# A vision tower with routed experts: one block, rotation by SBUF copies, values through DRAM, two queues for the last loads

### What does this kernel compute?

```python
h = patches @ W.T + b + pos_embd                      # 64 x 36 x 768 -> 64 x 36 x 256
h = layernorm(h + windowed_attention(h) @ Wo)         # 16 heads of 16
# feed-forward layer
a = rmsnorm(h, ln1_w)
q, k, v = a @ wq, a @ wk, a @ wv                      # 16 query heads, 8 key and value heads
q, k = q * cos + rot_half(q) * sin, k * cos + rot_half(k) * sin
x = h + causal_attention(q, repeat(k, 2), repeat(v, 2)) @ wo
g = rmsnorm(x, ln2_w)
topv, topi = top_k(softmax(g @ router_w), 2)
moe = sum over the two experts of weight * ((silu(g @ w_gate) * (g @ w_up)) @ w_down)   # width 896
out = layernorm(h + (x + moe))
```

### Which lines change?

There are six parts. The two blocks become one, so that each engine goes on from its attention part to its expert part by its own waits. The rotation of queries and keys is no matmul with a permutation matrix any more: four DMA copies inside SBUF swap quarters of 32 partitions (the weights' columns are ordered to fit, and the sign is in the sine table), and VectorE's arithmetic for it stands behind the second selection instead of ahead of the router's top-2. TensorE's embedding no longer waits for the rotated queries. The values are spread by one store to DRAM and three loads instead of nine SBUF copies. At the block change, ScalarE splits the first expert in two parts and zeroes the tails that GpSimd did, between them. The last loads go over two queues, GpSimd's and SyncE's, with four buffers instead of three.

```diff
-YRING = 3
+YRING = 4
-        with nc.Block() as block:              # attention; every engine's function is now
+        def attention_sp(sp): ...              # called first in the one block that is left
 
-                def spread_v(l):
-                    for h in range(3):
-                        for b in range(IPG):
-                            sp.dma_start(vrep[l][SEQ * h:SEQ * (h + 1), b],
-                                         vs[l][SEQ * b:SEQ * (b + 1)]).then_inc(AB[l]["vrep"], 16)
+            def store_v(l):
+                sp.dma_start(value_rows[l], vs[l][0:ROWS]).then_inc(AB[l]["v_out"], 16)
+
+            def spread_v(l, n):
+                sp.wait_ge(AB[l]["v_out"], 16 * n)
+                for h in range(3):
+                    sp.dma_start(vrep[l][SEQ * h:SEQ * (h + 1)],
+                                 value_rows[l].rearrange("(b k) d -> k b d", b=IPG)).then_inc(AB[l]["vrep"], 16)
...
-                        spread_v(0)
+                    store_v(0)
                 if live(step, 2):
+                    sp.wait_ge(qk_copied, now)
+                    for q in range(4):
+                        sp.dma_start(qk_rot[32 * q:32 * q + 32], qk_sb[32 * (q ^ 1):32 * (q ^ 1) + 32]).then_inc(rotated, 16)
+                if live(step, 0):
+                    spread_v(0, s + 1)
+                if live(step, 2):
...
-                        spread_v(1)
+                    store_v(1)
+                    spread_v(1, now)
 
 # VectorE: from behind select(0, Y, s) to behind select(1, X, s - 2)
                 if live(step, 2):
-                    dve.wait_ge(rotated, s - 1)
-                    V.tensor_tensor(qk_sin, Lb[3][:, 0:384], sinT, ALU.mult).then_inc(by_sin, 1)
+                    dve.wait_ge(rotated, 64 * (s - 1))
+                    V.tensor_tensor(qk_sin, qk_rot, sinT, ALU.mult).then_inc(by_sin, 1)
...
                     V.tensor_tensor(kk[:], c4[:, 2], s4[:, 2], ALU.add).then_inc(kk_ready, 1)
                     V.tensor_tensor(dg, ...).then_inc(AB[1]["qm"], 1)
 
 # TensorE
-                        T.matmul(Lb[3][:, 0:384], rotm, qk_sb, start=True, stop=True).then_inc(rotated, 1)
...
                     if step is None or step + 1 < GROUPS:
-                        if past(s - 1):
-                            pe.wait_ge(AB[1]["qm"], s - 1)
...
+                pe.wait_ge(totalled, GROUPS)
                 T.matmul(Lb[3][:, 0:EXPERTS], oneb[0:ROWS, :], totb[0:ROWS], start=True, stop=True).then_inc(counts_ready, 1)
 
 # ScalarE, behind its attention part
                 act.wait_ge(expert_loaded[0], 16)
-                A.activation(high[:, 0:EXPERT_COLS], raw[0][:], ACT.Copy).then_inc(high_part, 1)
+                A.activation(high[:, 0:FIRST_COLS], raw[0][:, 0:FIRST_COLS], ACT.Copy).then_inc(first_high, 1)
+                zero_tails(act, 1, tails_zeroed)
+                A.activation(high[:, FIRST_COLS:EXPERT_COLS], raw[0][:, FIRST_COLS:], ACT.Copy).then_inc(high_part, 1)
 # GpSimd
-                zero_tails(pool, 1, spare_zeroed)
 
 # VectorE, behind the plan
-                dve.wait_ge(high_part, 1)
+                dve.wait_ge(first_high, 1)
+                for i in range(2):
+                    dve.wait_ge(res_stored[i], 8 * GROUPS)
 
 # the last loads: k = 0 on GpSimd's queue, k = 1 on SyncE's
+        def load_rows(eng, b, k, done):
+            r0 = k * TOKENS + b * 2 * TILE
+            eng.dma_start(yrow[:, b % YRING, k], yk[r0:r0 + 2 * TILE, :].rearrange("(g r) d -> r g d", r=TILE)).then_inc(done, 16)
 # SyncE
+                for b in range(YRING):
+                    load_rows(sp, b, 1, second_row[b % YRING][0])
                 for b in range(BATCHES):
                     sp.wait_ge(out_ready, 2 * b + 2)
                     sp.dma_start(out[...], sums[:, 2 * b:2 * b + 2]).then_inc(out_stored, 16)
+                    if b + YRING < BATCHES:
+                        load_rows(sp, b + YRING, 1, second_row[b % YRING][0])
 # GpSimd
                 for b in range(BATCHES):
                     if b >= YRING:
                         pool.wait_ge(bank_sum, b - YRING + 1)
-                    for k in range(2):
-                        r0 = k * TOKENS + b * 2 * TILE
-                        pool.dma_start(yrow[:, b % YRING, k], yk[r0:r0 + 2 * TILE, :].rearrange("(g r) d -> r g d", r=TILE))\
-                            .then_inc(y_in[b % YRING], 16)
+                    load_rows(pool, b, 0, first_row[b % YRING][0])
```

More of the change, by code:

```diff
@@ L68, in program @@
     yk = nc.dram_tensor("token_rows_out", [2 * TOKENS, DIM], f32, kind="Internal").ap()
+    value_rows = [nc.dram_tensor(f"value_rows{l}", [ROWS, DIM], f32, kind="Internal").ap() for l in range(2)]
     residual = nc.dram_tensor("residual", [GROUPS * ROWS, DIM], f32, kind="Internal").ap()
@@ new lines, in attention_pool, with expand_v, low_x, low_o @@
+        def attention_pool(pool):
+            P.memset(nil[:], 0.0)
+            for l in range(2):
+                P.memset(vx[l], 0.0).then_inc(setup_pool, 1)
+                P.memset(pr[l], 0.0).then_inc(setup_pool, 1)
+                P.memset(qm[l], 0.0).then_inc(setup_pool, 1)
+            for i in range(3):
+                P.memset(xt[i], 0.0).then_inc(setup_pool, 1)
+            P.memset(zero[:, 0:DIM], 0.0).then_inc(setup_pool, 1)
+            pool.wait_ge(setup_pool, 10)
+            pool.wait_ge(consts_loaded, 16 * len(consts))
+            for l in range(2):
+                P.tensor_copy(vx[l][0:ROWS].rearrange("p b (h d) -> p b h d", d=VW)[:, :, :, HD],
+                              bc(hm3[0:ROWS], 1, [ROWS, IPG, CHUNKS * 3])).then_inc(setup_pool, 1)
+            def expand_v(l, n):
+                pool.wait_ge(AB[l]["vrep"], 48 * n)
+                if past(n - 1):
+                    pool.wait_ge(AB[l]["o"], n - 1)
+                shape = [ROWS, IPG, HEADS, HD]
+                P.tensor_tensor(vx[l][0:ROWS].rearrange("p b (h d) -> p b h d", d=VW)[:, :, 0:HEADS, 0:HD],
+                                vrep[l][0:ROWS].rearrange("p b (h d) -> p b h d", d=HD),
+                                hm3[0:ROWS, 0:HEADS].unsqueeze(1).unsqueeze(3).to_broadcast(shape),
+                                ALU.mult).then_inc(AB[l]["vx"], 1)
+            def low_x(l, n):
+                pool.wait_ge(AB[l]["xt"], 2 * n)
+                P.tensor_tensor(xt_parts[l][1][:], xt[l][:, :, 0:ROWS], xt_parts[l][0][:], ALU.subtract).then_inc(xt_low[l], 1)
+            def low_o(l, n):
+                pool.wait_ge(AB[l]["ot"], 2 * n)
+                P.tensor_tensor(ot_parts[l][1][:], ot[l], ot_parts[l][0][:], ALU.subtract).then_inc(ot_low[l], 1)
+            def body(s, par, step):
+                if live(step, 4):
+                    low_o(1, s - 3)
+                if live(step, 5):
+                    rows = last_rows(step, 5)
+                    pool.wait_ge(ranked, alone(pool, s - 4))
+                    P.tensor_tensor(totb[0:rows], totb[0:rows], cntb[0:rows], ALU.add).then_inc(totalled, 1)
+                if live(step, 3):
+                    expand_v(1, s - 2)
+                if live(step, 0):
+                    low_x(0, s + 1)
+                if live(step, 3):
+                    pool.wait_ge(AB[1]["mx"], s - 2)
+                    P.tensor_tensor(z[1][0:ROWS], z[1][0:ROWS], bc(mx[1][0:ROWS], 2, E4), ALU.subtract)\
+                     .then_inc(AB[1]["z"], 1)
+                if live(step, 2):
+                    low_x(1, s - 1)
+                if live(step, 5):
+                    rows = last_rows(step, 5)
+                    pool.wait_ge(slots_ready, alone(pool, s - 4))
+                    pool.wait_ge(gated, alone(pool, s - 4))
+                    for k in range(2):
+                        P.indirect_dma_start(xs, bass.IndirectOffsetOnAxis(slot[1 - par][0:rows, k:k + 1], 0),
+                                             h2k[k][1 - par][0:rows], None).then_inc(scattered[1 - par], 16)
+                if live(step, 2):
+                    pool.wait_ge(qk_copied, s - 1)
+                    P.tensor_tensor(qk_cos, qk_sb, cosT, ALU.mult).then_inc(by_cos, 1)
+                if live(step, 4):
+                    pool.wait_ge(rr_ready, s - 3)
+                    if past(8 * s - 32 - 8 * par):
+                        pool.wait_ge(res_stored[par], 8 * s - 32 - 8 * par)
+                    P.tensor_tensor(res[par][0:ROWS], rr[0:ROWS], hc[par][0:ROWS], ALU.add).then_inc(res_ready, 1)
+                if live(step, 1):
+                    low_o(0, s)
+                if live(step, 0):
+                    expand_v(0, s + 1)
+                if live(step, 2):
+                    pool.wait_ge(kk_ready, s - 1)
+                    P.tensor_tensor(kx[1], bc(kk[:], 1, [128, 4, ROWS]), bc(hm4b, 2, [128, 4, ROWS]),
+                                    ALU.mult).then_inc(AB[1]["kx"], 2)
+                if step == 1:
+                    pool.wait_ge(tokw_loaded, 16)
+                    for i, (w, w_parts) in enumerate(to_split):
```

(206 more changed lines are left out.)

959 lines of the change are left out of this document (347 added, 612 removed).

### What does the profiler show before the change?

One profiled execution on the slowest core, in us unless ns is written; L12 is line 12 of the kernel. 1 busy time (PEld: TensorE's weight loads), 2 busy tenths in 40 slices (PEclk: granted clock), 3 DMA queues, 4 the chain that ended last, 5 costly groups with the idle time before them and its releaser, 6 DMA issues. The chain is left out here.

```text
span 939.6 us, 20643 instructions
## 1 busy us (share of the span) xinstructions
PE 844.8 (90%) x6131; PEld 760.8 (81%) x6132; DVE 535.1 (57%) x1435; ACT 355.1 (38%) x941; POOL 547.4 (58%) x508
## 2 busy tenths in 40 slices
PE   5778899999999999999863299999999999999985
PEld 4667799999999999999753299999999999999941
DVE  1455466777767777667752654555545555455426
ACT  1434466555666565665542211111211112111115
POOL 2444476657666566665663597735547367873252
PEclk9989799999999999999975599999999999999999
DMA  6213522222222222212111444224131144442136
GB/s 205 54 44 133 188 63 65 71 63 64 78 57 74 64 63 68 70 52 63 53 48 45 150 163 159 88 90 151 34 146 28 34 137 148 145 144 82 55 107 212
DMA packets 61558, 88.29 MB, mean 94 GB/s; under 512 B 19381, under 2 KB 51178, under 8 KB 60500
## 3 DMA queue, kind: packets, MB, share of 16 engines
q1 hardware_dynamic: 49056, 41.29, 15.5%
q0 software_dynamic: 10544, 45.55, 14.0%
q10 hardware_dynamic: 1924, 1.03, 0.4%
HBM read 51.34 MB, written 22.80 MB: 79 GB/s over the span
## 5 line engine op out<-in xcount | busy, mean ns | idle before, releaser
L1207 DVE CAST act_high<-L 128x512 fp32r<-128x512 f32 x86 | 53.7, 625 | 168.0 <-PE L L1297 168.0
L1057 POOL TENSOR_TENSOR w_high<-raw,nil 128x5376 fp32r<-128x5376 f32 x7 | 64.0, 9149 | 78.9 <-PE L L1275 78.9
L358 POOL TENSOR_TENSOR ot_low<-work,ot_high 128x216 fp32r<-128x216 f32 x44 | 28.2, 641 | 131.2 <-ACT ot_high L488 131.2
L1273 PE MATMUL L<-w_high,act_high 128*128 x301 | 92.0, 306 | 0.0
L787 PE MATMUL L<-work 128*128 128x128 f32 x616 | 82.7, 289 | 4.3 <-ACT xt_high L458 3.3
L347 POOL TENSOR_TENSOR work<-work 108x768 f32<-108x768 f32 x44 | 69.5, 1579 | 28.6 <-DMA work<-work 28.6
L1275 PE MATMUL L<-w_high,act_low 128*128 x301 | 85.3, 283 | 0.0
L1274 PE MATMUL L<-w_low,act_high 128*128 x301 | 85.1, 283 | 0.0
L787 PEld LDWEIGHTS L<-work 128*128 128x128 f32 x616 | 76.2, 200 | 8.9 <-ACT xt_high L458 7.1
L1059 POOL TENSOR_TENSOR w_low<-raw,w_high 128x5376 fp32r<-128x5376 f32 x7 | 82.7, 11812 | 0.6
L1129 ACT ACTIVATE sg<-Y 128x384 f32<-128x384 f32 x43 | 21.2, 492 | 148.4 <-PE Y L1275 148.4
(11 more groups left out here) (229 smaller groups left out, 2418.8 us busy)
## 6 DMA issues: line engine op xcount, KB each, us to landing
raw<-in_expert_w POOLq DMA_DIRECT2D x8, 2688.0 KB, 9.3
work<-work SPq DMA_DIRECT2D x396, 36.0 KB
work<-in_patches SPq DMA_DIRECT2D x22, 324.0 KB, 3.0
xa<-expert_rows_in SPq DMA_DIRECT2D x43, 128.0 KB, 2.1
yt<-expert_rows_out POOLq DMA_DIRECT2D x42, 128.0 KB, 2.4
raw<-token_rows_out POOLq DMA_DIRECT2D x18, 256.0 KB, 4.3
expert_rows_out<-rr SPq DMA_DIRECT2D x22, 128.0 KB
expert_rows_out<-hc SPq DMA_DIRECT2D x21, 128.0 KB, 1.7
```

The source lines that it names most:

```text
L358: P.tensor_tensor(ot_parts[l][1][:], ot[l], ot_parts[l][0][:], ALU.subtract).then_inc(ot_low[l], 1)
L1057: P.tensor_tensor(h, raw[e % RAW][:], nil[:].to_broadcast([128, EXPERT_COLS]), ALU.add).then_inc(high_part, 1)
L1207: V.tensor_copy(high, src).then_inc(high_done, 1)
L1273: T.matmul(ps, x[0], w_high, start=start, stop=False)
```

### How long did it take before?

| | us |
|---|---|
| median of 3 runs | 940.93 |
| lowest and highest | 938.74, 943.82 |
| the profiled execution, its time | 941.18 |
| its span | 939.6 |
| busy TensorE matmul | 844.8 (90%) |
| busy VectorE | 535.1 (57%) |
| busy GpSimd | 547.4 (58%) |
| busy ScalarE | 355.1 (38%) |

### What did the forecast say?

It took TensorE to bound both stages, so savings lie only in waits; 940.9 + 13 (loop) + 1 (drain) - 10 (boundary) - 5 (end) - 3 (clock) = 937 us, range 924 to 948.

### Did it help?

The kernel now needs 3.1% more time.

The changed kernel takes 971.97 us (964.83 to 974.52) beside 942.38 us of the kernel before on the same chip: a ratio of 1.0307, with a 95% interval of 1.0261 to 1.0353. It is slower by 3%, and the prediction of 937 us (924 to 948) missed.

What follows compares the result with a forecast made beforehand.

Steps and rivals of the forecast that it cites:

- which chain would be hit: Attention loop: rotation arithmetic behind the second selection delays layer norm statistics, ScalarE's copy and POOL's low part, awaited by the output projection.
- place-only term: Attention loop: the new place of VectorE's rotation arithmetic costs 0.7 us a step net, +13 us over 19 steps.
- the strongest way to the slower side: Attention loop: the shifted VectorE chain costs 1.2 us a step and the clock gives nothing back, making 950 us.
- my 926 us: Whole kernel, faster side: other waits absorb the shift of VectorE's rotation arithmetic, making 926 us.
- the 14 us of the shift: Attention stage: moved rotation arithmetic, +13 us over the loop's steps and about 1 us more in the drain.
- the clock term: Attention loop: lighter work on TensorE may raise the granted clock a little, -3 us.
- what is hidden: Attention loop: removing the 0.88 us rotation matmul, run during ScalarE's eviction, gives about 0.1 us a step; copies and values' way add nothing.
- the boundary: Between the blocks: count, zeroing and split start some 8 us earlier, VectorE's plan avoids POOL's large subtraction; -10 us.
- the drain: Last steps of the attention: the moved arithmetic adds about 1 us more.
- the end: Last loads: two queues and a fourth buffer remove much of each bank's 1 to 1.4 us wait for rows, -5 us.

### Why was the prediction wrong?

**The main cause.** The kernel is slower because VectorE's three operations for the rotation of queries and keys were moved behind the second selection of the attention, where GpSimd works in SBUF at the same time (it spreads the values over the heads). There the 128x108 operation takes 1.46 us instead of 0.27, since it ends only when GpSimd's does; all that VectorE does behind it comes 1.9 us later; TensorE waits about 0.5 and 1 us a step for it, and in every second step the granted clock falls behind these waits. 17 steps of the loop take 374.7 us instead of 337.0. With these three operations ahead of the selection and all else of the change kept, the loop takes 335.1 us and the kernel 929.36 us against 938.93 of the kernel before.

**Right: which chain would be hit.** I said that the rotation's arithmetic left a stretch where VectorE is idle anyway and went ahead of the statistics, ScalarE's copy and GpSimd's low part that the output projection waits for. This is the chain that lengthened: TensorE's wait ahead of the output projection, none before, is 1.04 us and is ended by that low part.

**Wrong: the size of that term.** I gave the moved arithmetic 0.7 us a step and +13 us. With the clock it was 2.2 us a step and +37.7 us; at full clock the steps are of 21.2 and 21.4 us, 1.5 us longer than the 19.80 before. I had used the operations' durations from their old place, 1.16 us together, and had not looked at what GpSimd does in the new one, although the step's timeline had it: the spreading of the values runs there from 310.50 to 312.18. With GpSimd's order changed so that it did not overlap, the same three operations at the same new place cost 343.9 - 337.0 = 6.9 us in the loop beside the kernel before, or 8.8 us beside the kernel with them ahead of the selection, where 17 times 0.7 us are 11.9. So my place-only term was, if anything, too large, and the missing one is the overlap, to which I gave nothing: 30.8 us with the fall in clock that it brings. The stretch of the small operation alone, 1.46 - 0.27 = 1.2 us, is the difference between the step at full clock (21.3 us on average) and the 20.1 us without the overlap. I had named a shift of 1.2 us a step, at 950 us in all, as the strongest way to the slower side; the measured time is beyond that too. On the faster side my 926 us doesn't come out of my terms, which without the 14 us of the shift give 922.9 us. The Trainium skill, page "SBUF — State Buffer", section "SBUF: two separate sides", calls the port pair that VectorE and GpSimd share an exclusive lock that is held for a whole instruction, also against VectorE operations with two SBUF inputs. The traces agree in this: the stretched operations end 0.14 to 0.24 us behind GpSimd's.

**Wrong: the sign of the clock term.** I took -3 us, for a clock that rises as TensorE's loop gets lighter. The granted clock over the step was 1.00 before, so there was nothing to give back in the loop, and 0.93 in every second step after, where 3.6 us behind the new waits had 0.56, that is, mostly 1.2 GHz. It costs 1.6 us in such a step: in another execution of the same loop three of these steps ran at full clock and took 21.4 to 21.6 us instead of 23.0 to 23.2. With eight such steps, one of them hit less, I estimate some 12 of the loop's 37.7 us. The Trainium skill, page "TensorE: Matmul & The Clock Gate", section "HAM oscillation — how this bites in real kernels", describes a loop whose waits let the clock fall anew in every round. The trace agrees that it comes back, but here it fell in every second step only.

**Right: what is hidden.** I gave the removal of the rotation matmul 0.1 us a step, as it ran beside ScalarE's eviction, for which the next matmul waits anyway. With the arithmetic ahead of the selection the step fell from 19.80 to 19.65 us, all parts of the change together, and TensorE idles 0.36 us for that eviction. The copies inside SBUF and the values' way through DRAM, to which I gave nothing, cost nothing that shows in the loop.

**Nearly right: the boundary.** I gave -10 us to the two blocks becoming one. TensorE's wait ahead of the expert counts fell from 8.65 to 0.41 us, and the stretch from the counts to the first expert product by 0.7 us, some 9 us together. I had also counted on VectorE no longer meeting GpSimd's large subtraction. That came true, and its plan of the tiles and its low part of the weights were ready 4.2 us sooner behind the count, but TensorE then waited for the first tile's token rows, and most of it was lost. For the drain, the last steps of the attention, I had added 1 us; leaving the 8.2 us of the wait aside, it is 3.4 us longer.

**Wrong: the end.** I gave the two queues and the fourth buffer for the last loads -5 us; it was +3.2 us, and 4.4 and 5.3 us in two other kernels with the same end. I priced TensorE's waits but not the order on SyncE's queue, which puts the load of a batch's second half behind the store of the batch four earlier, and so behind the normalization: the fifth batch's second half is issued 5.3 us behind its first, and TensorE idles 4.78 us for it (5.3 and 5.5 us in the two others). With those loads issued as soon as their buffer is free, the stretch from the last indirect store to the end took 37.1 us instead of 40.7, against 37.5 in the kernel before, in one execution each. So the order took what was lost; why the second queue gained nothing even then stays open.

**Not foreseen: the start.** The time to the third group's keys is 7.1 us shorter, and 5.1 to 9.0 us shorter in the three other kernels with the change. But the kernel before with three operations added, which has nothing of the change, also got there 4.5 us sooner (109.3 us against 113.8), so that much can come without the change. The granted clock up to there was 0.90 before and 0.94 or 0.95 with the change. GpSimd's waits for spread values fell from 28.6 us (longest 12.7) to 17.2 us (longest 9.4) over the kernel, which fits four transfers instead of nine, but they were 17.7 us in that same kernel with nine. The cause stays open.

### What carries over to other kernels?

When an operation of VectorE moves, price it by what GpSimd does at the new place, not by its duration at the old one; a small operation with two operands in SBUF lasted until GpSimd's large one beside it had ended (1.46 us instead of 0.27). Two cheap repairs worked here: a slot where GpSimd is idle, and an order on GpSimd that lets the small producer finish first. In this loop, where TensorE had no slack, 1.3 to 1.6 us of new waits a step cost another 1.6 us in granted clock in every second step. On a queue that waits in order, loads belong ahead of the waits for later stages: behind them the two queues and the fourth buffer cost 3 to 5 us here, ahead of them they cost nothing.

### What did the runs show of the hardware?

- The overlap is not shared evenly. VectorE's 128x384 operation kept its 0.54 us while GpSimd's spreading of the values, begun 0.26 us earlier by the trace, took 2.16 us. It takes 1.50 us in the kernel whose order on GpSimd was changed and 1.68 in the kernel before, where it begins beside the last operation of the selection alone. The 128x108 operation, 0.04 us behind the 128x384 one, was held to GpSimd's end. The selection's last operation and the 128x384 one in close succession went first, the third did not.
- A tiny operation can be held as long as a large one: in the kernel before a VectorE operation on 1x8 values took 4.41 us beside a GpSimd subtraction of 128x1792 (3.97 us) and ended 0.03 us behind it, and it took 0.16 us in the changed kernel, where nothing ran on GpSimd then.
- The same waits of TensorE did not always lower its clock. The loop body ran at two lengths in turn, 21.2 and 23.0 us, but in another execution of the same loop three of the long steps kept the full clock and took 21.4 to 21.6 us, and the 17 steps 368.6 instead of 374.7 us. That is a spread of its own; the changed kernel's times lie between 964.83 and 974.52 us.
- The four copies inside SBUF took 2.44 us to issue, one behind the other, and each 2.0 us to land (median of 88).
